# Loading and multiplying the first projections by slices of the contraction, and a low-rank product in two matmuls instead of three

## What was changed

The x slices and the weights of key head 0 and of value pair 0 are one array now, four slices of 128 features with 384 + 128 + 256 columns (384 KB each). Each slice is split as one and multiplied at once, for the key head and for all three blocks of the value pair, into banks that are idle at that time. The third block was projected in unit 0 before. Four more warm-up matmuls stand behind the first slice's high products. The load of x by rows (512 KB) moves from the start to a place ahead of the first chunk of the feed-forward part, behind a wait for all projections.

In the low-rank product (x by a, g by a2) the stacked weight has four sections of 32 columns: it was high, high, high and zero, with the rest in a tile of its own; now the fourth section holds the rest. One matmul of all 128 columns by the high moving part and one of 96 columns by the moving rest take the place of three.

```diff
-    return [("k", 0), ("v", 0, 0)] + [("q", n) for n in range(LEAD)] + [("k", 1)]
+    return [("k", 0), ("v", 0, 0), ("v", 0, 1)] + [("q", n) for n in range(LEAD)] + [("k", 1)]
...
-VALUES_AT = [(-1, 0), (2, 4), (8, 9), (12, 13)]
+VALUES_AT = [(-1, -1), (2, 4), (8, 9), (12, 13)]
...
-SPLIT_LIMITS = {-1: 8, 0: 2, 1: 2, 2: 2, UNITS - 1: 1}
-AFTER_FILL = [1, 2, 1, 1, 1]
+SPLIT_LIMITS = {-1: 6, 0: 2, 1: 2, 2: 2, UNITS - 1: 1}
+AFTER_FILL = [0, 1, 0, 1, 1, 1, 1]
...
+        def fill_bank(f):
+            return (ps_pt, ps_outs, ps_o)[f] if f < LED_FILLS else ps_proj[f % 2]
...
-            sp.dma_start(x_raw[:, 0, :], x_cols[:, 0, :]).then_inc(x_loaded[0], 16)
+            for k in range(KD):
+                sp.dma_start(x_raw[:, k, :], x_cols[k, :, :]).then_inc(x_loaded[k], 16)
             load_w(0)
-            for k in range(1, KD):
-                sp.dma_start(x_raw[:, k, :], x_cols[:, k, :]).then_inc(x_loaded[k], 16)
-            load_w(1)
             sp.dma_start(cos_sin[:, :, :], rope).then_inc(rope_loaded, 16)
-            load_w(2)
-            load_w(3)
-            load_w(4)
+            for c in range(1, RAW_SLOTS):
+                load_w(c)
...
-            sp.dma_start(rows[:, :, :], x_rows).then_inc(rows_loaded, 16)
             for c in range(RAW_SLOTS, len(CHUNKS)):
+                if c == CHUNK_NO[FFN_CHUNKS[0]]:
+                    sp.wait_ge(fill_done, len(FILLS))
+                    sp.dma_start(rows[:, :, :], x_rows).then_inc(rows_loaded, 16)
                 load_w(c)
...
+            def project_first():
+                keys, blocks = ps_pt[:, 0:SEEN], (ps_outs[:, 0:2 * HEAD], ps_outs[:, BANK:BANK + 2 * HEAD], ps_o[:, 0:2 * HEAD])
+                w_k, w_v = slice(SEEN, SEEN + HEAD), slice(SEEN + HEAD, LED)
+
+                def with_hi(k):
+                    pe.wait_ge(x_hi_done, k + 1)
+                    pe.matmul(keys, x_hi[:, k, w_k], x_hi[:, k, 0:SEEN], start=k == 0, stop=False)
+                    for n, to in enumerate(blocks):
+                        pe.matmul(to, x_hi[:, k, n * P:(n + 1) * P], x_hi[:, k, w_v], start=k == 0, stop=False)
+
+                def with_lo(k):
+                    last = k == KD - 1
+                    pe.wait_ge(x_split, k + 1)
+                    pe.matmul(keys, x_hi[:, k, w_k], x_lo[:, k, 0:SEEN], start=False, stop=False)
+                    mm = pe.matmul(keys, x_lo[:, k, w_k], x_hi[:, k, 0:SEEN], start=False, stop=last)
...
+                    for n, to in enumerate(blocks):
+                        rows_of = slice(n * P, (n + 1) * P)
+                        pe.matmul(to, x_hi[:, k, rows_of], x_lo[:, k, w_v], start=False, stop=False)
+                        mm = pe.matmul(to, x_lo[:, k, rows_of], x_hi[:, k, w_v], start=False, stop=last)
...
+                for k in range(KD):
+                    with_hi(k)
+                    if k == 0:
+                        warm_up(LEAD_WARM_UPS)
+                    with_lo(k)
...
+            def stacked_sums(to, a, moving, start, stop):
+                if start:
+                    pe.matmul(to, a, moving[0], start=True, stop=False)
+                mm = pe.matmul(to[0:WHOLE, :], a[:, 0:WHOLE], moving[1], start=False, stop=False)
+                return mm if start else pe.matmul(to, a, moving[0], start=False, stop=stop)
...
-                    mm = three(ps_low[:, cols], w(chunk, slice(k * P, (k + 1) * P)), y(k, cols), k == 0, k == KD - 1)
+                    mm = stacked_sums(ps_low[:, cols], w(chunk, slice(k * P, (k + 1) * P))[0], y(k, cols), k == 0, k == KD - 1)
...
-                mm = three(ps_low2[:, 0:OWN], w(chunk, slice(DIM, DIM + P)), (g_hi[:, s, :], g_lo[:, s, :]), t == 0, t == HT - 1)
+                mm = stacked_sums(ps_low2[:, 0:OWN], w(chunk, slice(DIM, DIM + P))[0], (g_hi[:, s, :], g_lo[:, s, :]), t == 0, t == HT - 1)
```

More of the change, by code:

```diff
@@ L38 @@
 SECTION = 32
+WHOLE = 3 * SECTION
 NEG = float(np.finfo(np.float32).min)
@@ L46 @@
 WARM_UPS = 8
+LEAD_WARM_UPS = 4
+LED = SEEN + 3 * HEAD
+LED_FILLS = 3
 BANK = 512
@@ L80, in chunks_of @@
     if u < 0:
-        return [("k", 0), ("v", 0)] + [("q", n) for n in range(LEAD)] + [("k", 1)]
+        return [("q", n) for n in range(LEAD)] + [("k", 1)]
     fills = fills_of(u)
@@ L182, in attention_and_ffn @@
         w_lo = sb(ctx, "w_lo", [P, SPLIT_SLOTS, WIDE], f32r)
-        rows = sb(ctx, "rows", [P, BLOCKS, DIM])
         id_sb = sb(ctx, "id_sb", [P, P])
@@ L203, in attention_and_ffn @@
         masked = sb(ctx, "masked", [P, 4, BANK], f32r)
+        raw_ctx = ExitStack()
+        x_raw = sb(raw_ctx, "x_raw", [P, KD, LED])
+        raw_ctx.close()
         o_hi = sb(ctx, "o_hi", [P, 2, BLOCKS, BANK], f32r)
@@ L221, in attention_and_ffn @@
         start = nc.sbuf_bytes_remaining
-        x_raw = sb(x_ctx, "x_raw", [P, KD, SEEN])
-        x_hi = sb(x_ctx, "x_hi", [P, KD, SEEN], f32r)
-        x_lo = sb(x_ctx, "x_lo", [P, KD, SEEN], f32r)
+        x_hi = sb(x_ctx, "x_hi", [P, KD, LED], f32r)
+        x_lo = sb(x_ctx, "x_lo", [P, KD, LED], f32r)
         x_bytes = start - nc.sbuf_bytes_remaining
@@ L227, in attention_and_ffn @@
         start = nc.sbuf_bytes_remaining
+        rows = sb(ctx, "rows", [P, BLOCKS, DIM])
         G_SLOTS = PAIRED
@@ L243, in attention_and_ffn @@
         ps_pt, ps_o = bank("ps_pt"), bank("ps_o")
-        ps_out = [bank("ps_out0"), bank("ps_out1")]
+        ps_outs = bank("ps_outs", 2)
+        ps_out = [ps_outs[:, 0:BANK], ps_outs[:, BANK:2 * BANK]]
         tile_banks = [ps_proj[0][:, :], ps_proj[1][:, :], ps_scores[:, 0:BANK], ps_scores[:, BANK:2 * BANK]]
@@ L313, in splits_after @@
         def splits_after(n):
-            return SPLITS[-1][2 + sum(AFTER_FILL[:n]):2 + sum(AFTER_FILL[:n + 1])]
+            return SPLITS[-1][1 + sum(AFTER_FILL[:n]):1 + sum(AFTER_FILL[:n + 1])]
         def drains_of(u):
@@ L324, in by_token, with values_view @@
             return cos_sin[:, table, WINDOW:SEEN].unsqueeze(1).broadcast_to([P, 2, OWN])
+        def fill_bank(f):
+            return (ps_pt, ps_outs, ps_o)[f] if f < LED_FILLS else ps_proj[f % 2]
+        def values_view(f, n):
+            if f == 1:
+                return ps_outs[:, :].rearrange("p (n d) -> p n d", n=2)[:, :, 0:2 * HEAD]
+            return fill_bank(f)[:, 0:n * 2 * HEAD].rearrange("p (n d) -> p n d", n=n)
         def fill_view(v):
@@ L377, in w, with warm_up @@
                 return w_hi[:, s, cols], w_lo[:, s, cols]
+            def warm_up(times):
+                for _ in range(times):
+                    pe.matmul(ps_scores[:, 0:BANK], ones[:, 0:P], ones[:, :], start=True, stop=True)
             def x(k, cols):
@@ L382, in wait_bank @@
             def wait_bank(f):
-                if f < 2:
+                if f < LED_FILLS + 2:
                     return
@@ L390, in wait_bank @@
                     pe.wait_ge(by_cos_done, ROPE_NO[before] + 1)
+            def project_first():
[11 more added lines that the diff above has]
+                    mm = pe.matmul(keys, x_lo[:, k, w_k], x_hi[:, k, 0:SEEN], start=False, stop=last)
+                    if last:
+                        mm.then_inc(fill_done, 1)
+                    for n, to in enumerate(blocks):
+                        rows_of = slice(n * P, (n + 1) * P)
+                        pe.matmul(to, x_hi[:, k, rows_of], x_lo[:, k, w_v], start=False, stop=False)
+                        mm = pe.matmul(to, x_lo[:, k, rows_of], x_hi[:, k, w_v], start=False, stop=last)
+                        if last and n:
+                            mm.then_inc(fill_done, 1)
+                for k in range(KD):
[3 more added lines that the diff above has]
+                    with_lo(k)
             def project(fill):
                 kind, f, chunk = fill[0], FILL_NO[fill], fill[:2]
-                ps = ps_proj[f % 2]
+                ps = fill_bank(f)
                 if f < len(fills_of(-1)):
@@ L421, in project @@
                         for k, (a, b) in enumerate(operands):
-                            if f == 0 and n < 2:
-                                pe.wait_ge((x_hi_done, x_split)[n], k + 1)
                             mm = pe.matmul(ps[:, cols], a[a_part], b[b_part], start=(n, k) == (0, 0), stop=(n, k) == (2, KD - 1))
@@ L579, in _ @@
             pe.wait_ge(ones_set, 1)
-            for _ in range(WARM_UPS):
-                pe.matmul(ps_scores[:, 0:BANK], ones[:, 0:P], ones[:, :], start=True, stop=True)
-            for fill in fills_of(-1):
+            warm_up(WARM_UPS)
+            project_first()
+            for fill in fills_of(-1)[LED_FILLS:]:
                 project(fill)
@@ L652, in drain @@
                     act.activation(v_hi[:, blocks, j * 2 * HEAD:(j + 1) * 2 * HEAD],
-                                   ps[:, 0:n * 2 * HEAD].rearrange("p (n d) -> p n d", n=n), ACT.Copy).then_inc(v_hi_done, 1)
+                                   values_view(f, n), ACT.Copy).then_inc(v_hi_done, 1)
                     return
@@ L726, in gate_hi @@
```

(30 more changed lines are left out.)

## The program it belongs to

```python
# x: (2, 1024, 512); 32 query heads, 8 key/value heads of 128; window 128
q, k, v = x @ wq, x @ wk, x @ wv              # by head; rope on q and k
scores = q . k * 128**-0.5                    # allowed: i - 128 < j <= i
x = layernorm(x + (softmax(scores) @ v) @ wo)
def lora_linear(x, w, a, b):                  # rank 16
    return x @ w.T + (x @ a.T) @ b.T * 2.0
g = silu(lora_linear(x, w1, a1, b1)) * lora_linear(x, w3, a3, b3)   # 1376 hidden
x = layernorm(x + lora_linear(g, w2, a2, b2))
```

## The kernel as it stood

| | us |
|---|---|
| time, median of 3 runs | 252.69 |
| the profiled execution | 252.62 |
| its span, slowest core | 250.9 |
| TensorE busy in the span | 236.1 (94%) |
| VectorE busy | 192.6 (77%) |
| ScalarE busy | 151.6 (60%) |
| GpSimd busy | 127.2 (51%) |
| DMA queue of the loads, share of 16 engines | 48.9% |

### Its profile

One profiled execution on the slowest core, in us unless ns is written; L12 is line 12 of the kernel. 1 busy time (PEld: TensorE's weight loads), 2 busy tenths in 40 slices (PEclk: granted clock), 3 DMA queues, 4 the chain that ended last, 5 costly groups with the idle time before them and its releaser, 6 DMA issues.

```text
span 250.9 us, 4303 instructions; the slowest of 8 cores (248.6 to 250.9 us)
## 1 busy us (share of the span) xinstructions
PE 236.1 (94%) x1539; PEld 213.0 (85%) x1539; DVE 192.6 (77%) x275; ACT 151.6 (60%) x327; POOL 127.2 (51%) x121
## 2 busy tenths in 40 slices
PE   6799997989999999999999999999999999999990
PEld 2599986978999989999989989887879999989970
DVE  2468897888989989989899888967676358486754
ACT  3476787387597496576865857546724346567411
POOL 0036999998779849947797759523400000000001
PEclk9999999999999999999999999999999999999996
DMA  5999735134445525664425531356131068969102
GB/s 133 311 330 240 220 110 152 54 97 157 127 143 134 188 84 168 170 167 125 153 94 165 167 94 45 91 168 165 43 99 52 3 161 198 255 201 239 42 0 84
DMA packets 12261, 35.30 MB, mean 141 GB/s; under 512 B 1488, under 2 KB 2128, under 8 KB 12240
## 3 DMA queue, kind: packets, MB, share of 16 engines
q1 hardware_dynamic: 12240, 35.03, 48.9%
HBM read 34.50 MB, written 0.52 MB: 140 GB/s over the span
## 4 chain that ended last, share of the span: by engine, by line
PE 60%; DVE 5%; issue 5%; DMA 4%; POOL 3%; ACT 3%; POOLq 0%; ACTq 0%
PE ps_proj L373 7%; PE ps_proj L371 7%; PE ps_proj L372 7%; PE ps_out L372 6%; PE ps_out L373 6%; PE ps_out L371 6%; PE ps_scores L437 5%; DMA w_raw<-weights 4%; PE ps_o L371 3%; PE ps_o L372 3%; PE ps_o L373 3%; PE ps_pt L447 3%; POOL masked L823 2%; DVE w_lo L854 1%; ACT w_hi L641 1%
## 5 line engine op out<-in xcount | busy, mean ns | idle before, releaser
L854 DVE TENSOR_TENSOR w_lo<-w_raw,w_hi 128x1024 fp32r<-128x1024 f32 (+2 forms) x67 | 88.7, 1338 | 15.0 <-ACT w_hi L641 14.8
L641 ACT ACTIVATE w_hi<-w_raw 128x1024 fp32r<-128x1024 f32 (+2 forms) x74 | 65.9, 916 | 5.7 <-DMA w_raw<-weights 5.0
L797 POOL TENSOR_TENSOR swapped<-swapped,cos_sin 128x512 f32<-128x512 f32 (+1 forms) x24 | 32.0, 1334 | 36.9 <-ACT swapped L662 36.9
L371 PE MATMUL ps_proj<-x_hi,w_hi 128*128 128x256 f32 (+1 forms) x128 | 38.5, 301 | 0.0
L676 ACT ACTIVATE probs<-ps_scores,neg_max 128x128 f32<-128x128 f32 x64 | 22.7, 367 | 25.0 <-DVE neg_max L917 24.9
L373 PE MATMUL ps_proj<-x_hi,w_lo 128*128 128x256 f32 (+1 forms) x128 | 37.0, 289 | 0.0
L372 PE MATMUL ps_proj<-x_lo,w_hi 128*128 128x256 f32 (+1 forms) x128 | 37.0, 289 | 0.0
L831 POOL TENSOR_TENSOR rstd<-var_eps,minus_half 128x1 f32<-128x1 f32 x4 | 2.2, 550 | 66.0 <-DVE var_eps L955 66.0
L823 POOL TENSOR_SCALAR_AFFINE_SELECT masked<-pt_hi 128x512 fp32r<-128x512 f32 x32 | 25.6, 822 | 12.6 <-ACT pt_hi L683 12.6
L813 POOL TENSOR_TENSOR q_rot<-by_cos,swapped 128x512 f32<-128x512 f32 x16 | 30.3, 1895 | 2.2
L823 POOL TENSOR_SCALAR_AFFINE_SELECT masked<-pt_lo 128x512 fp32r<-128x512 f32 x32 | 26.1, 837 | 0.0
(11 more groups left out here) (138 smaller groups left out, 588.3 us busy)
## 6 DMA issues: line engine op xcount, KB each, us to landing
w_raw<-weights SPq DMA_DIRECT2D x47, 512.0 KB, 4.0
w_raw<-weights SPq DMA_DIRECT2D x16, 256.0 KB, 3.4
w_raw<-weights SPq DMA_DIRECT2D x11, 320.0 KB, 5.2
x_raw<-x_cols SPq DMA_DIRECT2D x4, 192.0 KB, 4.9
rows<-x_rows SPq DMA_DIRECT2D x1, 512.0 KB, 11.3
out<-rows SPq DMA_DIRECT2D x2, 256.0 KB, 2.3
cos_sin<-rope SPq DMA_DIRECT2D x1, 384.0 KB, 8.1
outside_sb<-outside SPq DMA_DIRECT2D x1, 256.0 KB, 11.1
```

The costliest lines, as they stand in the source:

```text
L371: pe.matmul(out_, a[0], b[0], start=start, stop=False)
L641: act.activation(w_hi[:, split_slot(chunk), 0:wide], w_raw[:, raw_slot(chunk), 0:wide], ACT.Copy).then_inc(w_hi_done, 1)
L797: pool.tensor_tensor(part, part, table, ALU.mult).then_inc(by_sin_done, 1)
L854: dve.tensor_tensor(out_, full, hi, ALU.subtract).then_inc(done, 1)
```

## Forecast, written ahead of the run

The prediction took TensorE's wait for slices to bound the start and GpSimd the pace behind it up to 56 us. Sum: 252.7 - 3.2 - 1.8 + 0.1 = 247.8 us, with 246.3 to 250.0 in 8 of 10 cases.

## On the chip

Change in run time: -0.93%.

The changed kernel takes 250.34 us (median of 20 runs) where the kernel before takes 252.46 us; the ratio is 0.9907, with a 95% interval of 0.9885 to 0.9928. The time is 2.1 us lower by the medians and 2.35 us by the ratio, which leaves out the slow runs, over 1.5% above the fastest (3 of 20 before, 7 of 20 now). The forecast had it 4.9 us lower. The profiled execution took 252.57 us, 2.2 us more than the median, and that is one core's doing.

A forecast was written before the change was run, and what follows sets the result against it.

The forecast's parts named there:

- the new front: Start of the kernel: first query 3 us earlier, the rotation behind it about 3.2 us earlier, counted as 3.2 us gained.
- the low-rank part: Low-rank products: 11 matmuls of 256 columns and 8 of 128 fewer, 1.3 + 0.5 = 1.8 us, all counting.
- the late load: Later load of x by rows holds back the first feed-forward chunk by some us, against slack; 0.1 us lost.
- The front ended when it was said to: Front's end: near 12.5 us at full pace, near 14 at half pace through the first slice; taken at 13.
- The fear that TensorE would run at half pace through the slices: Strongest opposite case: slow pace through all four slices, front no earlier, ScalarE's queue stalled 3 us; about 254 us.
- GpSimd sets the pace behind it: Behind the front, GpSimd idles until 20.52 us, then is busy 7.72 and 7.87 of 8 us up to 56 us.
- The size of the shift at GpSimd: GpSimd's start on the first query, 20.52 us before: the rotation behind that query moves by about 3.2 us.
- TensorE's spare time is free: Up to 56 us TensorE has spare time; the third value block's 1.4 us leaving unit 0 become waiting for GpSimd.

## Looking back

### Why less than half of the forecast gain came

The forecast was 247.8 us, 4.9 us less than before; the kernel takes 250.34. The forecast summed 3.2 us for the new front, 1.8 for the low-rank part, and 0.1 lost to the late load. With the front alone the kernel gained 1.2 us for the 3.2.

**The low-rank part was right in its total.** It was to be 1.8 us, for 11 matmuls of 256 columns and 8 of 128 less in a stage that TensorE fills. With this part alone the kernel took 250.69 us for 252.5, so 1.8 us less. Its two terms missed in opposite directions: the matmuls of 256 columns gave 1.0 us where 1.3 were forecast, and those of 128 columns 1.0 where 0.5 were. The latter had been put at 0.07 us each, but start 0.11 us apart in the kernel before, and in the new pair the one with 96 columns of weight takes 0.085 us.

**The front ended when it was said to, in part by luck.** The first query projection was forecast at 13 us and starts at 13.20 us on the slowest core, from 15.98 (medians of the cores: 13.1 from 15.8). But 13 was taken between 12.5 us at full pace and 14 at half pace through the first slice, with the last slice in at 9.3 us. That slice came at 10.14 us, 0.8 us late, and TensorE ran at full pace, 3.1 us from there to the first query. The two misses cancel. The fear that TensorE would run at half pace through the slices did not come true: in the second slice of core 6 matmuls of 256 columns start 0.12 us apart, the pace of later stages:

```profile
9.14 0.28 PE L434 MATMUL ps_outs<-x_lo,x_hi 128*128 128x256 f32 x1
...
9.26 0.28 PE L435 MATMUL ps_outs<-x_hi,x_lo 128*128 128x256 f32 x1
```

In the kernel before that pace was reached only at 14.10 us on the slowest core: the four matmuls that start at 13.27 us take up 0.83 us, the next four 0.47. So the full pace through the slices is a part of what the new front moves.

```profile
13.27 0.99 PE L424 MATMUL ps_proj<-w_hi,x_lo 128*128 128x256 f32 x4
14.10 0.63 PE L424 MATMUL ps_proj<-w_lo,x_hi 128*128 128x256 f32 x4
14.57 0.63 PE L424 MATMUL ps_proj<-w_hi,x_hi 128*128 128x256 f32 x4
```

**That GpSimd sets the pace behind it was right.** With 1.2 us of VectorE's work left out in unit 0, the next scores came 1.4 us earlier, but GpSimd's masks within 0.3 us of where they were, and nothing beyond the clock's share was won. With 4.1 us of GpSimd's work left out, the masks came 1.9 us earlier and the time fell to 248.28 us.

**The size of the shift at GpSimd was the first miss: 3.2 us forecast, 1.9 measured at unit 0's masks (median 36.6 for 38.5 us).** One part is how the old start was read: 20.52 us was that of the slowest core, and the median of the eight is 20.03; in the changed kernel it is 17.59, so 2.4 us. The other half microsecond is lost in GpSimd's work between there and the masks, which takes 19.0 us for 18.5, with 0.3 us of waiting in it. What changes there are the sums that end a query's rotation. The first takes 2.10 us now for 1.55, but the third takes 1.56 for 2.09 and gives that back; the fourth, right ahead of the masks, takes 2.08 for 1.29. The timelines of core 0, before and changed:

```profile
19.98 1.30 POOL L797 TENSOR_TENSOR swapped<-swapped,cos_sin 128x512 f32<-128x512 f32 x1 [4.62 <-ACT swapped L662]
21.43 1.55 POOL L813 TENSOR_TENSOR q_rot<-by_cos,swapped 128x512 f32<-128x512 f32 x1
...
27.33 2.09 POOL L813 TENSOR_TENSOR q_rot<-by_cos,swapped 128x512 f32<-128x512 f32 x1
...
37.26 1.29 POOL L813 TENSOR_TENSOR q_rot<-by_cos,swapped 128x512 f32<-128x512 f32 x1
```

```profile
17.57 1.30 POOL L854 TENSOR_TENSOR swapped<-swapped,cos_sin 128x512 f32<-128x512 f32 x1 [1.52 <-ACT swapped L721]
19.02 2.10 POOL L870 TENSOR_TENSOR q_rot<-by_cos,swapped 128x512 f32<-128x512 f32 x1
...
25.45 1.56 POOL L870 TENSOR_TENSOR q_rot<-by_cos,swapped 128x512 f32<-128x512 f32 x1
...
34.60 2.08 POOL L870 TENSOR_TENSOR q_rot<-by_cos,swapped 128x512 f32<-128x512 f32 x1
```

While the first sum runs, VectorE now splits weights of 128 x 1024, which the kernel before did ahead of the first query's drain:

```profile
18.62 1.34 DVE L911 TENSOR_TENSOR w_lo<-w_raw,w_hi 128x1024 fp32r<-128x1024 f32 x1 [0.40 <-ACT w_hi L700]
...
21.34 1.58 DVE L911 TENSOR_TENSOR w_lo<-w_raw,w_hi 128x512 fp32r<-128x512 f32 x1
```

The slow sum of the kernel before, the third, had such a split beside it too (from 26.68 us). In the first 60 us of the eight profiles all 212 of these sums that took 2.1 us had a split of 128 x 1024 beside them, and 58 of the 71 that took 1.3 us had no split beside them. The second row above shows the same from the other side: this split of 512 columns takes 1.58 us beside a busy GpSimd, and 0.69 us in the feed-forward part, where GpSimd is idle. No run moved one split alone, so that the overlap is the cause rests on these rows. By the Trainium skill, "GPSIMD Engine Reference", section Specifications, the two engines share their interfaces to SBUF and contend when a VectorE instruction has two SBUF inputs; the splits have two, and the trace agrees, with 2.10 for 1.29 us and 1.58 for 0.69 us.

**The step that failed outright was that TensorE's spare time is free.** The prediction let the third value block's 1.4 us, gone from unit 0, turn into waiting for GpSimd, at no cost. Together with the rest of TensorE's lead they turned into one wait of 2.2 us at 31 us, for unit 0's probabilities, where there had been waits of 0.4 us there, and of 1.7 and 1.0 us later on. On four of eight cores the granted clock was half (1.2 GHz) for 3.4 us behind it, in both profiles of the changed kernel; no core of the kernel before shows that in these units. In the second of these profiles the hit cores end 1.2 us after the others (247.1 for 245.9 us), and the time is the slowest core's. With the gap filled by nine idle matmuls the kernel takes 249.30 us, no core falls, and the feed-forward part starts 1.7 us earlier than before, where in the two profiles of the changed kernel it started 1.1 and 1.3 us earlier. The Trainium skill, "TensorE: Matmul & The Clock Gate", section "Why this matters for your kernels", says that idle time between bursts of matmuls brings the clock back to half; the trace agrees, with a gap of 2.1 to 2.2 us ahead of each fall in these units, and shows gaps of 1.0 to 1.7 us with none behind them.

**The main cause of the measured outcome, then:** of 2.1 to 2.35 us gained, 1.8 are the low-rank products. Of the front, which started the first query projection 2.6 us earlier on the median core, GpSimd's pace lets 1.7 us through, and the fall of the clock behind the new gap takes about 1 us of the time back. That makes 1.8 + 1.7 - 1.0 = 2.5 us. The late load of x by rows showed no cost in the trace, though no run had it alone: units 13 to 15 take the same 9.3 and 8.5 us as before. Still open is what the new waits for late weights at 222 us cost. They came on three cores in one profile of the changed kernel, up to 1.95 us with a fall of the clock behind it, and on one core with 0.3 us in the other.

### What to carry to other kernels

When a change starts TensorE earlier in a stage that another engine paces, ask where the lead will collect: several short waits may merge into one behind which the clock falls, and that costs time on top of the wait. A handful of idle matmuls in that place costs nothing if the engine would wait anyway, and here it was worth 0.4%. Read a forecast's starting point as the median of all cores, not from the slowest alone, and expect two-input work on VectorE that slides beside GpSimd's to slow both.

### What the runs showed of the hardware that was not expected

- One and the same gap (2.1 to 2.2 us, on all eight cores) was followed by half clock on cores 0, 5, 6 and 7 in one run and on 0, 2, 4 and 7 in another. The fall lasted 3.4 us each time, and it began up to 1.4 us after the work had resumed. Gaps of 1.0, 1.6 and 1.7 us had none behind them; one of 1.95 us at 222 us had one.
- A split of 128 x 512 on VectorE took 1.58 us beside GpSimd's work and 0.69 us without it. In the kernel before, a sum of 128 x 512 on GpSimd took 1.29 us with no such split beside it, 1.56 us with 0.4 us of one of 128 x 512, and 2.09 us with 0.9 us of one of 128 x 1024.
